# Key-score products of the first attention steps placed among the first score tiles, in place of fillers

## The diff under test

While the plan lays the first A tiles, it now puts a B product behind some of them: behind the tiles 12 to 14, 16 to 18 and 20 onwards, for head 0, 1 and 2 of the first group in turn and steps 0 to 2 of each. Those B products are left out at their old place. A tile followed by a B product has no filler, and the fillers now go on up to the first product of head 3. The waits on exponentials and masks count by the place in the new order; the data and the number of products are the same.

```diff
+SOON = 3
...
     rest = len(turns) - ahead
+    tiles, soon = 0, []
     while at < ahead:
         plan.append(turns[at])
+        if turns[at][0] == "A":
+
+            g, m = divmod(tiles - 3 * HQ, HQ)
+            if 0 <= g < 3 and m < SOON:
+                soon.append(("B", m, g))
+                plan.append(soon[-1])
+            tiles += 1
         at += 1
...
-            plan.append(("B", m, g))
+            if ("B", m, g) not in soon:
+                plan.append(("B", m, g))
...
-        def masked_before(m):
-
-            return 4 * (2 * HQ * (m // NS) + sum(columns(k)[1] is not None for k in range(m % NS)))
+        exps = [x[1:] for x in plan if x[0] == "B"]
+        exps_number = {x: n for n, x in enumerate(exps)}
+        masks = [x for x in exps if columns(x[0])[1] is not None]
+
+        def made(numbers, m):
+
+            return max(n + 1 for n, x in enumerate(numbers) if x[0] == m)
...
-                        pe.wait_ge(b_exp, 4 * k + i + 1)
+                        pe.wait_ge(b_exp, exps_number[k, i] + 1)
...
-                first_key_score = sum(x[0] == "A" for x in plan[:plan.index(("B", 0, 0))])
+                last_alone = sum(x[0] == "A" for x in plan[:plan.index(("B", 0, 3))])
                 pe.wait_ge(v9_ready, 4)
-                for x in plan:
+                for at, x in enumerate(plan):
...
-                        if n < first_key_score:
+                        if n < last_alone and plan[at + 1][0] != "B":
                             fill(7, 1)
...
-                        pe.wait_ge(b_exp, 4 * (k + 1))
+                        pe.wait_ge(b_exp, made(exps, k))
...
-                                pe.wait_ge(b_masked, masked_before(k + 1))
+                                pe.wait_ge(b_masked, made(masks, k))
...
-                        act.wait_ge(b_scores, n + 1)
+                        act.wait_ge(b_scores, exps_number[k, i] + 1)
...
-                        pool.wait_ge(b_exp, n + 1)
+                        pool.wait_ge(b_exp, exps_number[k, i] + 1)
```

## The computation

```python
def _L1_attn_ref(embedded, Wq, bq, Wk, bk, Wv, bv, gamma, beta):
    ...
    qk = jnp.einsum('bhqd,bhkd->bhqk', q, k)
    qk = jnp.where(jnp.isnan(qk), -jnp.inf, qk)
    qk = qk / jnp.float32(np.sqrt(s))
    p = jax.nn.softmax(qk, axis=-1)
    ...
    mask = jnp.triu(jnp.ones((s, s), dtype=p.dtype), k=0)
    p = p * mask
    z = jnp.einsum('bhqk,bhkd->bhqd', p, v)
    ...
```

## Baseline

| what | value |
|---|---|
| time, median of 3 (lowest to highest) | 861.21 us (860.94 to 866.54) |
| profiled execution: its time, its span | 861.27 us, 859.5 us |
| mean granted TensorE clock | 0.911 |
| busy, share of span: TensorE, VectorE, ScalarE, GpSimd | 79%, 68%, 53%, 38% |
| first A tile, first B product | 344.8 us, 369.1 us |
| last A tile, last B product | 726.7 us, 758.9 us |

### Profiler output for the unedited kernel

How to read it: one execution, slowest core, us unless ns; L and a number is a source line. 1 busy time by engine, 2 the same in 40 slices (tenths; PEclk the granted TensorE clock), 3 DMA queues, 4 the chain that set the end, 5 groups by cost and what they waited for, 6 DMA issues and landing times.

```text
span 859.5 us, 14563 instructions
## 1 busy us (share of the span) xinstructions
PE 681.5 (79%) x4698; PEld 367.1 (43%) x4698; DVE 580.3 (68%) x1141; ACT 454.9 (53%) x872; POOL 330.4 (38%) x767
## 2 busy tenths in 40 slices
PE   4186876464419988899999999999999999952993
PEld 4172323453409975433434333342333423421893
DVE  5547998825624457988787787879978797333343
ACT  2046610233106625077786777867767677851661
POOL 0634663246433424231423433242432354161342
PEclk9997999577558999999999999999999999985997
DMA  8354920044130014620201102020010000012103
GB/s 262 119 165 78 286 34 1 15 133 116 36 94 24 26 53 130 179 59 2 56 2 37 21 2 57 1 58 1 21 37 3 1 2 2 5 35 57 46 28 102
DMA packets 56930, 51.33 MB, mean 60 GB/s; under 512 B 6152, under 2 KB 46804, under 8 KB 56600
## 3 DMA queue, kind: packets, MB, share of 16 engines
q1 hardware_dynamic: 52168, 42.19, 18.8%
q0 software_dynamic: 4544, 7.60, 3.4%
q10 hardware_dynamic: 144, 0.61, 0.2%
HBM read 30.04 MB, written 21.80 MB: 60 GB/s over the span
## 4 chain that ended last, share of the span: by engine, by line
PE 53%; DVE 18%; issue 6%; DMA 5%; POOL 3%; ACT 1%; SPq 0%; ACTq 0%; POOLq 0%; DVEq 0%
PE PS L1090 14%; PE PS L1057 11%; PE PS L1016 11%; DVE ARENA L1831 6%; PE PS L790 6%; PE PS L801 5%; DVE XN L1387 1%; DVE STATS L1360 1%; POOL slots_x L1885 1%; DVE X L1436 1%; DMA ARENA<-slots_x 1%; PE PS L682 1%; PE PS L740 1%; PE PS L1045 1%; POOL slots_x L1896 1%
## 5 line engine op out<-in xcount | busy, mean ns | idle before, releaser
L1831 DVE TENSOR_REDUCE ARENA<-PS 128x1 f32<-128x1024 f32 x256 | 299.7, 1218 | 59.0 <-PE PS L1016 58.4
L1325 ACT ACTIVATE ARENA<-PS 128x512 f32<-128x512 f32 x512 | 273.0, 607 | 75.1 <-PE PS L1057 69.9
L1057 PE MATMUL PS<-ARENA 75*128 75x512 bf16 x512 | 160.9, 381 | 0.0
L1016 PE MATMUL PS<-ARENA 72*128 72x512 bf16 x512 | 154.0, 382 | 7.7 <-DVE ARENA L1831 3.8
L1090 PE MATMUL PS<-ARENA 128*8 128x128 f32 (+8 forms) x1920 | 151.2, 429 | 1.2 <-POOL ARENA L2007 0.9
L2007 POOL TENSOR_SCALAR_AFFINE_SELECT ARENA<-ARENA 128x128 f32<-128x128 f32 x256 | 73.9, 295 | 122.8 <-ACT ARENA L1325 122.5
L1057 PEld LDWEIGHTS PS<-ARENA 75*128 75x128 bf16 x512 | 47.5, 97 | 86.7 <-ACT ARENA L1325 38.3
L1016 PEld LDWEIGHTS PS<-ARENA 72*128 72x128 bf16 x512 | 41.7, 98 | 83.2 <-DVE ARENA L1831 30.5
L1706 DVE TENSOR_TENSOR ARENA<-PS,ARENA 128x512 f32<-128x512 f32 x46 | 31.8, 692 | 66.7 <-PE PS L790 66.7
L1090 PEld LDWEIGHTS PS<-ARENA 128*32 128x32 f32 (+2 forms) x1920 | 43.2, 97 | 76.8 <-issue 40.8
L1915 POOL DMA_INDIRECT tokens_y<-ARENA x46 | 44.6, 970 | 75.0 <-DVE ARENA L1715 72.8
(11 more groups left out here) (190 smaller groups left out, 880.1 us busy)
## 6 DMA issues: line engine op xcount, KB each, us to landing
ARENA<-pack_dram SPq DMA_DIRECT2D x8, 514.0 KB, 12.8
ARENA<-slots_x SPq DMA_DIRECT2D x16, 256.0 KB, 3.7
slots_y<-ARENA SPq DMA_DIRECT2D x32, 128.0 KB, 3.3
ARENA<-q_parts SPq DMA_DIRECT2D x21, 192.0 KB
ARENA<-k_parts SPq DMA_DIRECT2D x21, 192.0 KB
slots_x<-FILL SPq DMA_DIRECT2D x2, 1483.5 KB, 18.3
ARENA<-slots_x SPq DMA_DIRECT2D x10, 258.0 KB, 4.2
k_parts<-ARENA SPq DMA_DIRECT2D x10, 256.0 KB, 3.5
```

The source lines that it names most:

```text
L1016: ins = nc.tensor.matmul(PS[:, slot + c, :], Q3[0:KQ, G % Q3R, g, i * P:(i + 1) * P], K3[0:KQ, G % Q3R, g, c * 512:(c + 1) * 512], start=T ...
L1057: nc.tensor.matmul(PS[:, bank, 0:w], K3[0:MR + 3, G % Q3R, i, j * P:(j + 1) * P], Q3[0:MR + 3, G % Q3R, i, half * 512:half * 512 + w], sta ...
L1325: nc.scalar.activation(PT[:, n % NPT, 0:w], PS[:, bank_of[x], 0:w], ACT.Exp).then_inc(b_exp, 1)
L1831: nc.vector.tensor_reduce(NM[:, k % 4, i:i + 1], PS[:, slot:slot + 2, :].rearrange("p b n -> p (b n)"), AX.X, ALU.max, negate=True).then_i ...
```

## Measured

New time over old: 1.0049, so close to no change.

The changed kernel takes 865.65 us (median of 27 runs, 858.26 to 871.03), the kernel before 861.13 us (27 runs, 856.63 to 866.54): a ratio of 1.0049, 95% interval 1.0031 to 1.0068. It is slower by half a per cent, where 860.4 us had been forecast.

A forecast was written before the change was run, and what follows sets the result against it. VectorE was taken to bound the first score tiles and TensorE the stretch from 380 to 395 us. The sum was 861.2 - 1.1 + 0.3 = 860.4 us, expected between 858.8 and 862.2 us.

The forecast's parts named there:

- The step that failed: First score tiles, 357.0 to 368.9 us: moved products keep TensorE as busy, so no change of the granted clock, 1.00.
- its term: Stretch 380 to 395 us: eight products, 1.7 us, leave TensorE's bound stretch; gain 0.9 to 1.5 us, most likely 1.1.
- a late row of maxima: First key-score product behind tile 12, near 358.6 us: its row may land only near 359; 0.3 us delay likely.
- VectorE's first two waits: VectorE's six tiles after the moved products' gain become the limit; only the first wait, 0.88 us, and part of following ones can close.
- The named way to the slower side: First score tiles: row lands 2 to 3 us late, VectorE loses about 2.5 us; 862.6 us, no separate chance given.
- microseconds to spare: Early key-score products of the other two heads: their rows of maxima were said to have some microseconds.

## Afterwards

### Why the prediction was wrong

**The cause of the outcome.** The change made the kernel slower because it took eight fillers (matmuls whose results nobody uses) away from a stretch in which TensorE is not the bound, and most executions then ran at a lower mean granted clock. Three such executions were traced, one of the changed kernel and two of variants without the eight fillers: each shows the clock falling to 0.50 (1.2 of 2.4 GHz) in that stretch and staying there for 13 to 20 us. With the eight fillers left out of the kernel before and nothing else changed it took 864.96 us, a ratio of 1.0050 (1.0036 to 1.0064), the same loss as the change's 1.0049 (1.0031 to 1.0068). With fillers of half the width put back behind the moved products, the changed kernel took 860.50 us, a ratio of 1.0017 (0.9990 to 1.0044). With the loads of the next heads' queries and keys issued later, the changed kernel took 865.47 us without these half fillers and 860.11 us with them, ratios of 1.0064 (1.0042 to 1.0087) and 0.9987 (0.9962 to 1.0012). Leaving out the fillers makes the loss whether the products are moved or not, and restoring TensorE's load takes it away.

**The step that failed.** The prediction said that the moved products keep TensorE as busy as the fillers, so that the clock would not change. It gave no row for this, and the trace of the kernel before spoke against it: a filler takes 0.60 us by itself and a product 0.38. In comparable stretches of 11.90 us TensorE's busy time went from 11.26 to 9.74 us, and that of its weight loads from 5.63 to 3.32 us. In one trace of the changed kernel the clock of the stretch stays at 1.00, in the other it falls; by the mean clocks it falls in most executions. Of 41 executions of the changed kernel with a recorded clock, 33 have a mean granted clock below 0.907; of 41 of the kernel before, one has. The prediction took the fillers for work that costs nothing to replace, when holding the clock was what they did.

The Trainium skill says in "TensorE: Matmul & The Clock Gate", Part 1, that "the default state is throttled, and activity releases the throttle". The traces agree as far as this goes: with a filler behind each tile the clock stood at 1.00, and with eight of them left out it fell to 0.50 in the same stretch, VectorE's pace being the same up to the fall (1.13 us per tile). They also show that less activity need not bring the fall, as in the one trace of the changed kernel at 1.00.

**What the fall costs.** From the first score tile to the values' product of the third step the kernel before needs 35.08 us. Where the clock fell, it was 42.94 us in the changed kernel, 40.98 us in the kernel before with the eight fillers left out, and 38.72 us in the changed kernel with its large loads issued later. The first is 8.5 us above the 34.44 us of the changed kernel at full clock, and the two executions differ by 7.8 us (868.32 and 860.51); the second is 5.9 us above the kernel before, and these executions differ by 6.7 us (867.96 and 861.27). So the loss of a traced execution is about what its stretch lost, and the 4.5 us of the medians (865.65 less 861.13) lies within what such falls cost. At the lower clock one tile and one product follow the next after 1.28 us (products starting at 366.74 and 368.02 us in one trace), more than VectorE's 1.13 us per tile: TensorE becomes the bound where VectorE had been.

**The gain was smaller than its term, and the total does not show it.** Moving eight products was to give 0.9 to 1.5 us, less 0.3 us for a late row of maxima. In the execution of the changed kernel whose clock held, the same stretch takes 34.44 instead of 35.08 us, 0.64 us less. It comes from VectorE's first two waits behind its unbroken run of maxima, which shrank from 0.88 to 0.44 us and from 0.74 to 0.52 us; they did not close, as the values' product of the first step (1.28 us of TensorE) still stands ahead of the next tile. In the two traces with half fillers the two waits are as short, but the stretch is only 0.15 and 0.21 us below the kernel before: TensorE waited 0.73 and 0.40 us for the first product's row there, and 0.48 and 0.72 us for GpSimd's split of the next maxima. These are single traces, and a gain of this size cannot be seen in the total: with half fillers and the later loads the kernel took 860.11 us against 860.42, a ratio of 0.9987 (0.9962 to 1.0012). That the profiled execution, at 860.51 us, lies so near the 860.4 us forecast is luck: it is one of the few whose clock held.

**The named way to the slower side exists, but is not the main cause.** The prediction's strongest rival was that the row of maxima which a moved product needs lands late behind the stores, with TensorE waiting in order; it put the wait at 2 to 3 us. Of the five traces with moved products, four show the first product waiting for its row, for 0.40 to 0.73 us, and one shows no wait. In one trace the first product of the next head, which had been given microseconds to spare, waited 1.53 us. With the next groups' loads issued later, that second wait was gone in the trace, but the kernel still took 865.47 us (ratio 1.0064, 1.0042 to 1.0087), with the clock falling to 0.50 three tiles later. The Trainium skill states in "DMA: Bandwidth & Descriptors", section "Queues, rings and completion order", that a DMA's semaphore increment lands only after every earlier write from the same DMA engine. One trace would fit that: a product waited 1.53 us for a row of 3 KB with 576 KB of queries issued ahead of it, and did not with these issued behind it. But in two other traces, with the same queries ahead, it did not wait, so no run here shows that this rule made the wait.

**What stays open.** Two of twelve executions with half fillers alone were still near 869 us, and none of twelve when the loads were issued later as well. A row wait could be what lowered the clock there; no trace of such an execution was taken. It is also open what decides, in one and the same changed kernel, whether the clock falls: it held in one of its two traces.

### What to carry to other kernels

Before a filler is replaced by useful work, compare what each gives TensorE in time: useful work that is shorter than the filler lightens the load, and the clock may fall in that stretch and cost more than the work saved. Restore the difference with a shorter filler; here half the width was enough for ten of twelve executions, and for twelve of twelve once no large load stood ahead of the small rows. One profile at full clock does not show such a loss: read the granted clock of the other executions beside their times before explaining a median.

### What the runs showed of the hardware

The clock fell although TensorE had no long pause. In the kernel before with the eight fillers left out TensorE's waits ahead of the fall were 0.53 us in each tile; in the changed kernel with the loads issued later none was longer than the 0.46 us ahead of the first product, and 0.36 us in the three tiles before the fall.

It also did not come back as soon as TensorE was busy. At the lower level TensorE was busy, by the profile, for 2.00 of 2.00 us in most windows (never less than 1.61), yet the clock stayed at 0.50 from 362 to 382 us in one trace, from about 366 to 386 us in another and from about 366 to 379 us in a third. A fall that began in a few light tiles thus slowed the dense work behind them too.

The same kernel went either way: 8 of 41 recorded executions of the changed kernel kept a mean granted clock of 0.907 or more (median 859.9 us), the other 33 did not (median 866.2 us).
